# First layer of a two-layer graph network: the destination rows for the segment maxima come by one indirect DMA of POOL per eight steps

## The edit

A table in DRAM, `windows_d`, holds for each group of 512 edges its row of 513 destinations. SP writes it once with two transfers, before the steps. DVE makes, also once, the group number of each of a round's 16 rows. In each round POOL copies the round's 16 numbers into a small tile and starts one indirect DMA that gathers the 16 rows into `drow`. SP's transfer of two rows in each step is gone. Two of SP's waits that stood ahead of that transfer now stand between the two `feat` transfers: the wait for POOL's `s_arg` (in every even step, before at the end of every odd one), and, in the eighth step, the wait for the walk's next entries (`s_steps`). The waits on `s_pen` and `s_gap` go from SP to POOL.

```diff
+        windows_d = nc.dram_tensor("windows_scratch", (GROUPS, G * P + 1), F32).ap()
...
+            sp.dma_start(windows_d[:, 0:G * P - 1], nodes_d[0:GROUPS * G * P].rearrange("(g n) -> g n", n=G * P)[:, 0:G * P - 1]).then_inc(s_windows, 16)
+            sp.dma_start(windows_d[:, G * P - 1:G * P + 1],
+                         nodes_d[1:1 + GROUPS * G * P].rearrange("(g n) -> g n", n=G * P)[:, G * P - 2:G * P]).then_inc(s_windows, 16)
...
                 sp.dma_start(feat[:, k, 0, TD:TD + MSG], attr[bass.ds(row, P), :]).then_inc(s_msg[k], 16)
+                if k % BATCH == 0:
+                    wait(sp, s_arg, SpStep(st.i, k + BATCH + ROUND).batch() - VS // BATCH + 1)
+                if k == ROUND - 1 and follows:
+                    sp.wait_ge(s_steps, walked)
                 sp.dma_start(feat[:, k, 1:G, TD:TD + MSG],
                              attr[P:E, :][bass.ds(rest, (G - 1) * P), :].rearrange("(g p) c -> p g c", p=P)).then_inc(s_msg[k], 16)
...
-                if k == 0:
-                    wait(sp, s_pen, freed)
-                    wait(sp, s_gap, freed)
-                    wait(sp, s_drow, rows)
-                if k % BATCH == BATCH - 1:
-                    wait(sp, s_arg, SpStep(st.i, k + 1 + ROUND).batch() - VS // BATCH + 1)
-                if k == ROUND - 1 and follows:
-                    sp.wait_ge(s_steps, walked)
-                sp.dma_start(drow[n:n + 2, bass.ds(half, 1), :].rearrange("p k e -> p (k e)"), from_prev).then_inc(s_drow, 16)
...
+            def rows_stage(st):
+
+                n, par = st.round(), st.k // ROUND
+                wait(pool, s_drow, 16 * (n - 1))
+                pool.tensor_copy(drow_at[:, par:par + 1], drow_i[:, bass.ds(n, 1)]).then_inc(s_drowat, 1)
+                pool.wait_ge(s_drowat, n + 1)
+                wait(pool, s_pen, n - 1)
+                wait(pool, s_gap, n - 1)
+                wait(pool, s_small, n - 1)
+                pool.nop(nofuse=True)
+                pool.indirect_dma_start(drow[:, par, :], None, windows_d,
+                                        bass.IndirectOffsetOnAxis(ap=drow_at[:, par:par + 1], axis=0)).then_inc(s_drow, 16)
...
                     at(i, k, (gather_stage, 0))
+                    if k % ROUND == ROUND // 2:
+                        rows_stage(Step(i, k))
...
-                act.wait_ge(s_drow, 16 * ROUND * (n + 1))
+                act.wait_ge(s_drow, 16 * (n + 1))
...
-                dve.wait_ge(s_drow, 16 * ROUND * (n + 1))
+                dve.wait_ge(s_drow, 16 * (n + 1))
```

More of the change, by code:

```diff
@@ L190, in build @@
         gap, pm, ms = (oh_all[0:ROWS, (QS + j) * G * P + 1:(QS + j + 1) * G * P + 1] for j in (1, 2, 3))
+        drow_i, drow_sel = sb("drow_i", [ROWS, STEPS // ROUND], I32), sb("drow_sel", [ROWS, ROUND])
+        drow_at = sb("drow_at", [ROWS, 2], I32)
         rel0 = sb("rel0", [P, 2, ROUND, G])
@@ L323, in build @@
         s_ex, s_wv, s_agg, s_acc = sem("s_ex"), sem("s_wv"), sem("s_agg"), sem("s_acc")
-        s_wdump, s_steps = sem("s_wdump"), sem("s_steps")
+        s_wdump, s_steps, s_windows, s_drowi, s_drowat = sem("s_wdump"), sem("s_steps"), sem("s_windows"), sem("s_drowi"), sem("s_drowat")
         s_far = sem("s_far")
@@ L632, in took_load, with step_load @@
                              tables_d[:, bass.ds(grp * G, G), :]).then_inc(s_took[st.k], 16)
-            def step_load(st, half, other, landed, formed, freed, rows, walked):
-                k, r, n = st.k, st.k % QS, 2 * st.k
+            def step_load(st, half, other, landed, formed, walked):
+                k, r = st.k, st.k % QS
                 follows = exists(SpStep(st.i + 1, 0), STEPS)
@@ L643, in step_load @@
                     took_load(SpStep(st.i + 1, k), later, other, landed, formed)
-                from_prev = nodes_d[bass.ds(grp * G * P, G * P + 1)].rearrange("(a n) -> a n", a=1).to_broadcast([2, G * P + 1])
                 wait(sp, s_feat, st.before(KS))
                 sp.dma_start(feat[:, k, 0, TD:TD + MSG], attr[bass.ds(row, P), :]).then_inc(s_msg[k], 16)
+                if k % BATCH == 0:
+                    wait(sp, s_arg, SpStep(st.i, k + BATCH + ROUND).batch() - VS // BATCH + 1)
+                if k == ROUND - 1 and follows:
+                    sp.wait_ge(s_steps, walked)
                 sp.dma_start(feat[:, k, 1:G, TD:TD + MSG],
@@ L653, in step_load @@
                 sp.dma_start(qb[:, r, :], q_d[bass.ds(blk * P, P), :]).then_inc(s_q[r], 16)
-                if k == 0:
-                    wait(sp, s_pen, freed)
-                    wait(sp, s_gap, freed)
-                    wait(sp, s_drow, rows)
-                if k % BATCH == BATCH - 1:
-                    wait(sp, s_arg, SpStep(st.i, k + 1 + ROUND).batch() - VS // BATCH + 1)
-                if k == ROUND - 1 and follows:
-                    sp.wait_ge(s_steps, walked)
-                sp.dma_start(drow[n:n + 2, bass.ds(half, 1), :].rearrange("p k e -> p (k e)"), from_prev).then_inc(s_drow, 16)
             def step_loads(i):
                 half, other = parity(i), parity(i + 1)
-                landed, formed, freed, rows, walked = (v if isinstance(i, int) else sp.compute_val(v) for v in (16 * (i + 1), i, i - 1, 16 * ROUND * i, 16 * (i + 2)))
+                landed, formed, walked = (v if isinstance(i, int) else sp.compute_val(v) for v in (16 * (i + 1), i, 16 * (i + 2)))
                 for k in range(ROUND):
-                    step_load(SpStep(i, k), half, other, landed, formed, freed, rows, walked)
+                    step_load(SpStep(i, k), half, other, landed, formed, walked)
             for k in range(ROUND):
@@ L777, in _ @@
                 pool.wait_ge(s_nout[k], 48 * (FG // 2))
+            pool.wait_ge(s_drowi, 4)
+            pool.wait_ge(s_windows, 32)
+            def rows_stage(st):
[9 more added lines that the diff above has]
+                                        bass.IndirectOffsetOnAxis(ap=drow_at[:, par:par + 1], axis=0)).then_inc(s_drow, 16)
             def gather_stage(st):
@@ L1313, in _ @@
             dve.wait_ge(s_cmp, 6)
+            dve.tensor_tensor(drow_sel[:, :], ident[0:ROWS, 0:ROWS:2], ident[0:ROWS, 1:ROWS:2], ALU.add).then_inc(s_drowi, 1)
+            by_round = late_row[0:ROWS, 0:STEPS].rearrange("p (n r) -> p n r", r=ROUND)
+            dve.wait_ge(s_drowi, 1)
+            dve.tensor_tensor(by_round, istep[0:ROWS, :].rearrange("p (n r) -> p n r", r=ROUND),
+                              drow_sel[:, :].unsqueeze(1).to_broadcast([ROWS, STEPS // ROUND, ROUND]), ALU.mult).then_inc(s_drowi, 1)
+            dve.wait_ge(s_drowi, 2)
+            dve.tensor_reduce(late_row[0:ROWS, STEPS:STEPS + STEPS // ROUND], by_round, AX.X, ALU.add).then_inc(s_drowi, 1)
+            dve.wait_ge(s_drowi, 3)
+            dve.tensor_copy(drow_i[:, :], late_row[0:ROWS, STEPS:STEPS + STEPS // ROUND]).then_inc(s_drowi, 1)
             dve.tensor_copy(walk_all[:, 0:STEPS - ROUND, 0], istep[0:1, ROUND:STEPS])
```

## The computation

```python
rel_t = last_update[src] - t
rel_t_enc = jnp.cos(rel_t[:, None] * time_w[None, :] + time_b)
edge_attr = jnp.concatenate([rel_t_enc, msg], axis=-1)      # msg: 400000 x 64
q = q_all[dst].reshape(-1, HEADS, CH)                       # 2 heads of 64
k = k_all[src].reshape(-1, HEADS, CH)
v = v_all[src].reshape(-1, HEADS, CH)
e = (edge_attr @ We).reshape(-1, HEADS, CH)
k = k + e
alpha = jnp.sum(q * k, axis=-1) / math.sqrt(CH)
m = jax.ops.segment_max(alpha, dst, num_segments=N)
ex = jnp.exp(alpha - m[dst])
denom = jax.ops.segment_sum(ex, dst, num_segments=N)
out_e = (v + e) * (ex / (denom[dst] + 1e-16))[:, :, None]
out = jax.ops.segment_sum(out_e.reshape(-1, HEADS * CH), dst, num_segments=N) + x @ Wskip + bskip
x = _layernorm(x + out)
# second layer
agg = jax.ops.segment_sum(vals[:, None] * x[cols], rows, num_segments=N_NODES)
x = _layernorm(x + jnp.einsum('nc,oc->no', agg, W) + b)
```

## Where the time went without the edit

| | |
|---|---|
| median of 3 runs | 12837.32 us (12822.57 to 12861.9) |
| the profiled execution's own time | 12841.05 us |
| its span in the profile | 12839.2 us |
| PE busy | 8918.3 us (69%) |
| DVE busy | 8503.3 us (66%) |
| POOL busy | 7450.3 us (58%) |
| ACT busy | 4458.2 us (35%) |
| share of the 16 DMA engines, 2000 to 6000 us | 0.55 |
| granted TensorE clock, 2000 to 6000 us | 0.79 |

### Profiler output for the unedited kernel

The page is one execution under the profiler, slowest core; times in us unless marked ns, Lnnn a source line. Parts: engine busy times, 40 slices in busy tenths (PEclk is TensorE's granted clock), DMA queues, the critical chain, the costliest instruction groups (busy, mean ns, idle before and its releaser), DMA issues. The chain is left out here.

```text
span 12839.2 us, 265221 instructions
## 1 busy us (share of the span) xinstructions
PE 8918.3 (69%) x52864; PEld 8260.7 (64%) x52865; DVE 8503.3 (66%) x20487; ACT 4458.2 (35%) x18126; POOL 7450.3 (58%) x7644
## 2 busy tenths in 40 slices
PE   5566676667666677677646666777778877777755
PEld 2566666666666666666646555777777777777754
DVE  6666776777676676676784444666666666666656
ACT  1344444444444444444433232222222222222200
POOL 0666666666666666666636666666666665666620
PEclk7777877777877777777775555667776667777778
DMA  4555555555555555555532111344444444444433
GB/s 147 137 141 140 141 144 139 143 142 147 139 141 140 140 141 142 138 143 142 141 83 58 56 57 58 98 110 110 109 109 110 110 109 110 110 110 111 112 103 97
DMA packets 1646739, 1526.64 MB, mean 119 GB/s; under 512 B 796583, under 2 KB 1367619, under 8 KB 1646499
## 3 DMA queue, kind: packets, MB, share of 16 engines
q1 hardware_dynamic: 1374244, 848.34, 26.5%
q0 software_dynamic: 272384, 677.07, 18.7%
HBM read 1269.62 MB, written 254.87 MB: 119 GB/s over the span
## 5 line engine op out<-in xcount | busy, mean ns | idle before, releaser
L785 POOL DMA_INDIRECT kv<-kv_scratch,arena x3520 | 3526.8, 1002 | 2540.8 <-issue 1444.0
L834 POOL DMA_INDIRECT message_scratch<-ohT,idx x3232 | 3465.6, 1072 | 2182.9 <-issue 1407.4
L1035 PE MATMUL bank<-oh,kve 128*128 128x128 f32 x8640 | 1764.8, 373 | 814.6 <-DVE arena L1764 687.7
L1035 PEld LDWEIGHTS bank<-oh,kve 128*128 128x128 f32 x8640 | 1581.3, 271 | 973.8 <-DVE arena L1764 778.0
L1104 ACT ACTIVATE arena<-arena,weights 128x65 f32<-128x65 f32 x7040 | 1771.6, 337 | 3.4 <-PE bank L943 2.5
L1006 PE MATMUL bank<-ones,featT 98*128 98x1 f32 x6464 | 1197.8, 307 | 820.0 <-ACT kv L1187 517.8
L1006 PEld LDWEIGHTS bank<-ones,featT 98*128 98x128 f32 x6464 | 1185.2, 274 | 866.4 <-issue 788.9
L1453 DVE TENSOR_TENSOR arena<-kv,bank 128x512 f32<-128x512 f32 x880 | 600.5, 682 | 1478.0 <-remote 1370.6
L1111 ACT ACTIVATE featT<-bank 96x512 f32<-96x512 f32 x880 | 519.8, 591 | 2947.7 <-remote 1233.8
L1024 PE MATMUL bank<-acc,oh 128*128 x6464 | 1396.7, 377 | 67.9 <-issue 65.8
L943 PE MATMUL bank<-arena,oh 128*128 128x130 f32 x7040 | 1312.3, 345 | 183.1 <-issue 112.0
(11 more groups left out here) (220 smaller groups left out, 12445.0 us busy)
## 6 DMA issues: line engine op xcount, KB each, us to landing
kve<-message_scratch SPq DMA_DIRECT2D x2160, 129.0 KB
kve<-nodes_scratch SPq DMA_DIRECT2D x880, 256.0 KB
feat<-in_edge_attr_dram SPq DMA_DIRECT2D x880, 96.0 KB
feat<-block_scratch SPq DMA_DIRECT2D x812, 98.0 KB
kv<-kv_scratch,arena POOLq DMA_INDIRECT x3520
arena<-q_scratch SPq DMA_DIRECT2D x880, 64.0 KB
message_scratch<-ohT,idx POOLq DMA_INDIRECT x3232
feat<-in_edge_attr_dram SPq DMA_DIRECT2D x880, 32.0 KB
```

Of the source, the lines that this page charges most:

```text
L785: pool.indirect_dma_start(kv[:, k, g, :], None, kv_d, bass.IndirectOffsetOnAxis(ap=took[:, j, g, 0:1].bitcast(I32), axis=0)).then_inc(s_ga ...
L834: pool.indirect_dma_start(msg_d, bass.IndirectOffsetOnAxis(ap=idx[:, k, g:g + 1], axis=0), sum_ring[:, k % RING1, g, :], None).then_inc(s_ ...
L1035: op = pe.matmul(banks[SEG_BANKS[sg.slot(BR)]][:, 0:P], mt[:, sg.slot(MT), a, 0:C], seg_oh[:, sg.slot(MT), a, :], start=(a == 0), stop=(a ...
```

## On the chip

Change in run time: +0.26%.

The change made the kernel slower by a quarter of a per cent: 12853.81 us (median of 37 runs, 12825.63 to 12873.82) against 12822.39 us for the kernel before (median of 37 runs, 12784.45 to 12861.9). The ratio is 1.0026, with a 95% interval of 1.002 to 1.0031. That is 31.4 us, or 0.29 us for each of the first layer's 110 rounds of eight steps. In the two traces 28 us of the difference lie in the first layer's steps, and 3 us ahead of them, where the table is written.

What follows compares the result with a forecast made beforehand. It took SP's issuing to bound the first layer: 5.8 - 2 = 3.8 us a round less, cut to 2.4 us over 110 rounds, about 260 us, less 10 us for the table, gives 12590 us, range 12320 to 12900.

Steps and rivals of the forecast that it cites:

- The kernel is bound by SP's issuing.: First layer: SP's issuing, not a computing engine, sets the pace; PE stands 7.1 us a round for edge attributes.
- SP's relief: One of six transfers a step leaves SP: eight row loads of 0.73 us, 5.8 us a round less.
- The walk's wait: SP waits for the walk's entries between the eighth step's two attribute loads: 2 us a round more.
- POOL has room, 10 us a round.: POOL stands 10 us a round for DVE's release, room for some 1.7 us of indirect DMA and small copy.
- The strongest way to the other side: DMA system's pace makes SP's gaps, one transfer fewer wins nothing, walk's wait adds 2 us: 13050 us; slower over 0.3%: 0.22.
- Writing the table: Writing the table once was put at 10 us, taken off the gain of about 260 us.
- comes next: Some of the 3.8 us a round is lost where POOL or DVE comes next, leaving 2.4 us.

Runs made afterwards that it cites:

- SP's relief alone: The changed kernel with POOL's row gather in the first two rounds only, those rows standing in for all later ones: 12711.3 us, 0.9909 of the kernel before.

## Looking back

### Why the prediction was wrong

The main cause of the outcome: the change takes one transfer a step off SP, which is worth 0.9%, and gives POOL one indirect DMA a round, which costs 1.3%, because the round is paced by POOL's indirect DMAs and by what becomes visible late while they run. SP's relief alone took 12711.3 us beside 12829.87 us for the kernel before (1.1 us a round less); POOL's copy and row gather alone, added to the kernel before, took 12989.69 us (1.45 us a round more). Together that is 0.3% slower, and the whole change measured 0.26% slower.

- **"The kernel is bound by SP's issuing."** This is the step that failed, together with the one that POOL's waiting is room (below), for which an indirect DMA was put at nothing. It rested on PE standing 7.1 us a round for the edge attributes and on SP hardly waiting for a semaphore. Both are true, but PE's wait lay within a longer one: while POOL's gathers run, DVE and ACT can be late to see what PE has finished (in the trace after, a product ended by the record at 4041.37 us and was signalled at 4049.06). By this reading, a load that comes late within such a time costs little. With the load wait of 505.4 us in 4000 gone, PE was idle only 104 us less, ACT stood for PE as long as before (1868 us, before 1895), and DVE 217 us longer (1148, before 931). With one of four gathers left out and SP's transfers unchanged, the kernel before fell from 12627.28 us (on the chip of that run) to 11428.05 us, and SP was 11.8 us early instead of 3.8. So SP's lead hung on the gathers as much as on its own work.
- **SP's relief, forecast as 5.8 us a round.** The term counted eight distances of 0.73 us as if SP's time were the round's. SP gained a lead (14.1 us instead of 3.8), and the round 1.1 us. The gap at the round's end, which was read from one round as 7.3 us, is still there (mean 6.0 us before, 5.5 us after).
- **The walk's wait, forecast as 2 us a round against the change** (SP's wait for its next eight entries, now ahead of the load for which PE waits). It cost nothing that shows: with both moved waits put back to the end of a step the kernel took 12870.08 us, 1.0035 of before, and the changed kernel 1.0026, with intervals that overlap. With 14 us of lead SP can stand a wait of 2 us.
- **"POOL has room, 10 us a round."** POOL's wait for DVE was read as slack. It is the tail of POOL's own burst: where DVE had stood for PE, it restarts 1.2 to 2.0 us after the last gather of two steps (medians), and only then frees the buffer for which POOL waits. An indirect DMA more, alone on the kernel before, cost 1.45 us a round. It moves the restart by 1.4 us, between the gathers and the encodings (from 2.04 to 3.47 us after the last gather of source rows) as well as behind the encodings (3.42 us; 12875.7 us in all, 1.0039 of before). But POOL does have room for computing: 1.75 us of multiplications a round in that place left the gain of SP's relief standing (0.9919 of before, and 0.9909 without them). The wait has room for the one kind of work and not for the other, and the prediction took them as one.
- **The strongest way to the other side** (the gaps in SP's issue are the pace of the DMA system, one transfer fewer wins nothing, and the walk's wait adds its 2 us, 13050 us) was right that the gaps aren't SP's own work: with one gather of four left out, the gap at the round's end fell from 6.0 to 2.4 us with all of SP's transfers there. That the pace of the DMA system makes them isn't shown; the DMA engines moved 157 GB/s in that kernel's steps, and 141 before. Both of its prices were wrong: one transfer fewer won 118.6 us, and the wait cost nothing that shows.
- **Mis-sized by how much.** The sum was 2.4 us a round faster; the terms that the runs show are -1.1 us for SP and +1.45 us for POOL, +0.35 us in sum, and 0.29 us were measured. Writing the table was forecast as 10 us and took 3. The prediction kept 1.4 us of its 3.8 back for what "comes next" on POOL or DVE; that this is near POOL's price is luck, since it counted the copy and the row gather as covered by POOL's wait. The measured time lies near the upper end of the range, 12320 to 12900 us, but the direction was wrong.

The Trainium skill (DMA: Bandwidth & Descriptors, "Issuing engines are not separate DMA queues" and "Rules for kernel authors") says that DMAs of all issuing engines run on the same 16 DMA engines, and that spreading them only saves issue time. The runs agree as to SP: an issue less in each step gave 0.9%. They add that an issue on POOL isn't free for the others, at 1.3% for one indirect DMA more beside 32 in a round.

What stays open is how the gathers hold PE's signals. The runs tell indirect DMAs from computing on POOL, and show that one more delays the release by 1.4 us wherever it stands behind the gathers, so that the release follows it by 1.6 us in one place and by 0.65 us in the other. Whether making the descriptors, their transfer or the landing does it wasn't tried. How PE's late signals and SP's slow instructions hang together wasn't either. The comparison with the multiplications is one between two chips, each beside the kernel before.

### What to carry to other kernels

A wait of an engine for the one that frees its buffers is no room as long as that release itself follows the end of the waiting engine's burst; look at what starts within 1 or 2 us of the burst's end, each time. When a load wait of PE is read as the bound, check what the readers behind PE do in the same time: here DVE and ACT stood for PE longer than PE stood for the load, and taking the load wait away moved idle time and hardly the end. Add up all releasers of a wait before it is called longer: a part of ACT's only changed its label. And read a gap from all rounds, not from one. Before moving a transfer to POOL as an indirect DMA, price it as one more gather of a loop that such gathers pace (1.4 us here), not by POOL's idle time.

### What the runs showed of the hardware that was not expected

- While POOL issues indirect DMAs back to back, PE's completions can be seen late by others, and several groups then become visible within 0.25 us. In the trace after, over the steps 200 to 760, DVE stood for over 2 us at this place 234 times, and began 3.2 to 7.7 us (the middle eight tenths) after the record's end of the product. With three gathers a step in place of four it stood so 37 times, and 206 times before the change.
- SP's instructions slow down in the same time. In the trace before, from 2000 to 6000 us, 3003 of SP's instructions or gaps between two of them took 0.65 to 0.8 us, where most take under 0.1 us. Counted from the start of each burst of gathers of two steps, 63 of them (2%) fall in the first 2 us, which are 14% of the time, 2757 (92%) in the 10 us after that, 71% of the time, and the rest behind it. That is 42 such stretches a round; with three gathers a step in place of four, and as many instructions of SP, there are 19. The distances between SP's transfers show it, here before the change:

```profile
4006.69 0.02 SPq L646 DMA_DIRECT2D feat<-in_edge_attr_dram  x1
4008.89 0.73 SPq L647 DMA_DIRECT2D feat<-in_edge_attr_dram  x1
4011.81 0.70 SPq L650 DMA_DIRECT2D kve<-nodes_scratch  x1
...
4016.34 0.36 SPq L646 DMA_DIRECT2D feat<-in_edge_attr_dram  x1
4016.90 0.39 SPq L647 DMA_DIRECT2D feat<-in_edge_attr_dram  x1
4017.59 0.36 SPq L650 DMA_DIRECT2D kve<-nodes_scratch  x1
```

The same three transfers are 5.1 us apart in the one step and 1.3 us in the other. A sequence of issues with such stretches in it reads as an engine that is too busy, and was read so here; it is an engine that is slowed, by what in the gathers is open.
